# Two loads change queue and the second block of an LSTM's input is turned one unit later

## The diff under test

x's second block and the I and F columns of Wx are no longer loaded from ScalarE's queue but from SyncE's, in the order x's first block, Wx (four pieces), x's second block, Wh, and the loads of Wh no longer wait for Wx. TensorE turns x's second block after unit (0,0) and no longer ahead of it. ScalarE copies it to x_high after the gates of unit (0,0), to xT one unit later, and starts the G and O banks of the last unit one unit later. VectorE makes one piece of wx_low where it made x_low of the second block, and that x_low after the first H. The one filling matmul comes before unit (1,1) and no longer after unit (1,0), which is the same place in TensorE's order save for the steps around it.

```diff
--- before.py
+++ after.py
@@ -53,7 +53,7 @@
 ORDER = [G, O, I, F]
 
 WARM = 1
-FILL = [0, 0, 1, 0]
+FILL = 1
 BANK_ENDS = (O, F)
 
 LOW_FROM = 4
@@ -680,11 +680,11 @@
         @block.sync
         def _(sp):
             load_x(sp, 0)
-            for k in range(KD):
-                load_wx(sp, OG, k)
-
+            for half in (OG, IF):
+                for k in range(KD):
+                    load_wx(sp, half, k)
+            load_x(sp, 1)
             for k in range(C):
-                sp.wait_ge(wx_in[OG][KD - 1], 16)
                 load_wh(sp, k)
 
             sp_y(sp, main)
@@ -760,9 +760,6 @@
         def _(act):
             act.dma_start(b_rows[0:GATES * C, :], b_in_dram.rearrange("(r n) -> r n", n=P)).then_inc(b_in, 16)
             act.dma_start(b_rows[GATES * C:, :], h0.rearrange("(r n) -> r n", n=P)).then_inc(b_in, 16)
-            load_x(act, 1)
-            for k in range(KD):
-                load_wx(act, IF, k)
 
             nc.scalar.activation(spare[:, :], nc.const_aps.tensor(0.0, [P, 1], F32), ACT.Sigmoid)
             act_x_high(act, 0)
@@ -773,7 +770,6 @@
 
             act.wait_ge(z_started[1][1], 1)
             act_start_z(act, *UNITS[-1], [F], False)
-            act_x_high(act, 1)
 
             turns = [(m, b, c) for m in range(SWEEPS) for b, c in UNITS]
             for now, following in zip([None] + turns, turns + [None]):
@@ -785,8 +781,10 @@
                         act_x_squares(act, b)
                     if m == LOW_TO + 1 and c == 1:
                         act_wh_squares(act, b)
+                if now == turns[1]:
+                    act_start_z(act, *UNITS[-1], [G, O])
                 if not now:
-                    act_xT(act, 1)
+                    act_x_high(act, 1)
                 if now:
                     m, b, c = now
                     act_tanh_cell(act, main, m, b, c, m < CHEAP, m >= BY_TANH)
@@ -798,7 +796,7 @@
                     if now and now[0] == LOW_FIRST[k] and now[2] == 0:
                         act_low_H(act, now[1], k)
                 if following == turns[1]:
-                    act_start_z(act, *UNITS[-1], [G, O])
+                    act_xT(act, 1)
                 if following == turns[-1]:
                     act_wh_squares(act, 2)
             act_y(act, main, 0)
@@ -847,10 +845,11 @@
 
             product(0, 0, 0)
             scan(0, 0, 0)
-            dve_x_low(dve, 1)
+            dve_wx_low(dve, OG, 0)
             product(0, 0, 1)
             scan(0, 0, 1)
             h(0, 0, 0)
+            dve_x_low(dve, 1)
             dve_wh_round(dve, 0)
             dve_delta(dve, 0, 0, 0)
             dve_wh_round(dve, 1)
@@ -876,7 +875,7 @@
                     dve_delta(dve, *last)
                 if following:
                     dve_product(dve, main, *following, following[0] < CHEAP, following[0] >= BY_TANH)
-                if now in turns[4:12:2]:
+                if now in turns[6:12:2]:
                     dve_wx_low(dve, OG if m == 1 else IF, b)
                 if now == turns[12]:
                     for k in range(C):
@@ -952,12 +951,15 @@
             pe.wait_ge(xT_copied, 1)
             for _ in range(WARM):
                 pe_zeros(XT_BANK[:, 0:W])
-            pe_transpose_x(pe, 1)
             for b, c in UNITS:
-                if (b, c) == UNITS[2]:
-                    pe.wait_ge(x_high_made, BLOCKS)
+                if (b, c) == UNITS[1]:
+                    pe_transpose_x(pe, 1)
+                if (b, c) == UNITS[3]:
                     pe.wait_ge(xT_copied, BLOCKS)
                     pe_clear_z(pe, *UNITS[-1], z_cleared, [1])
+                    pe.wait_ge(main.gate_done[0][0], gates_by(1))
+                    for _ in range(FILL):
+                        pe_zeros(z_of(0, 0, G))
                 pe.wait_ge(x_high_made, b + 1)
                 pe.wait_ge(z_started[b][c], GATES)
                 for g in ORDER:
@@ -968,10 +970,6 @@
                                               start=False, stop=True, skip_group_check=True)
                     if g in BANK_ENDS:
                         mm.then_inc(main.z_ready[b][c], 1)
-
-                for _ in range(FILL[UNITS.index((b, c))]):
-                    pe.wait_ge(main.gate_done[0][0], gates_by(1))
-                    pe_zeros(z_of(0, 0, G))
 
             pe.wait_ge(starts_made, 5)
             for m in range(SWEEPS - 1):
```

## What the kernel has to compute

```python
# x (8, 512, 256), h0 (8, 256), Wx (256, 1024), Wh (256, 1024), b (1024,), all fp32
xW = jnp.einsum('ntd,dg->ntg', x, Wx) + b
c0 = jnp.zeros_like(h0)
def step(carry, xw_t):
    prev_h, prev_c = carry
    a = xw_t + prev_h @ Wh
    i = jax.nn.sigmoid(a[:, :Hd])
    f = jax.nn.sigmoid(a[:, Hd:2 * Hd])
    o = jax.nn.sigmoid(a[:, 2 * Hd:3 * Hd])
    g = jnp.tanh(a[:, 3 * Hd:])
    next_c = f * prev_c + i * g
    next_h = o * jnp.tanh(next_c)
    return ((next_h, next_c), next_h)
(_, _), hs = jax.lax.scan(step, (h0, c0), jnp.swapaxes(xW, 0, 1))
return x + jnp.swapaxes(hs, 0, 1)
```

## The kernel as it stood

| | us |
|---|---|
| time, median of 3 runs (lowest, highest) | 110.33 (109.98, 110.47) |
| profiled execution, its own time | 109.75 |
| its span on the slowest core (the 8 cores: 107.4 to 107.9) | 107.9 |
| VectorE (DVE) busy | 98.5 (91%) |
| TensorE (PE) busy | 85.9 (80%) |
| ScalarE (ACT) busy | 89.6 (83%) |
| Wx loads, two on SyncE's queue, issue to landing | 5.2 |
| Wx loads, two on ScalarE's queue, issue to landing | 6.9 |
| x's first block, issue to landing | 3.4 |
| x's second block, issue to landing | 4.9 |
| Wh loads, two, issue to landing | 5.7 |

### Profiler output for the unedited kernel

How to read it: one execution, slowest core, us unless ns; L and a number is a source line. 1 busy time by engine, 2 the same in 40 slices (tenths; PEclk the granted TensorE clock), 3 DMA queues, 4 the chain that set the end, 5 groups by cost and what they waited for, 6 DMA issues and landing times.

```text
span 107.9 us, 2014 instructions; the slowest of 8 cores (107.4 to 107.9 us)
## 1 busy us (share of the span) xinstructions
PE 85.9 (80%) x665; PEld 61.6 (57%) x665; DVE 98.5 (91%) x248; ACT 89.6 (83%) x225; POOL 4.1 (4%) x29
## 2 busy tenths in 40 slices
PE   5979875789888898888878898868778896669960
PEld 2345653656665575655766677545665684355750
DVE  0398699999999999999999999999999999998992
ACT  0596996988988798888999888989899999999830
POOL 7250000000000000000000000000000000000000
PEclk9999999999999999999999999999999999999997
DMA  1985800000000000000000000000000000000041
GB/s 46 269 191 166 270 32 0 9 3 0 0 0 0 0 6 0 0 0 0 0 6 0 3 0 0 0 0 6 0 3 0 0 0 0 6 0 0 0 163 35
DMA packets 1742, 3.27 MB, mean 30 GB/s; under 512 B 186, under 2 KB 708, under 8 KB 1732
## 3 DMA queue, kind: packets, MB, share of 16 engines
q1 hardware_dynamic: 1280, 2.36, 8.3%
q10 hardware_dynamic: 452, 0.79, 2.4%
HBM read 2.63 MB, written 0.52 MB: 29 GB/s over the span
## 4 chain that ended last, share of the span: by engine, by line
DVE 60%; ACT 19%; issue 12%; PE 4%; DMA 3%; ACTq 1%; DVEq 0%
DVE cell L505 21%; DVE product L493 8%; DVE H_int L517 7%; ACT gates L424 5%; ACT tanh_cell L445 4%; DVE H L521 4%; ACT gates L421 3%; DVE Z L480 3%; DMA b_rows<-h 3%; ACT forget L440 2%; DVE delta L546 2%; DVE delta L533 2%; ACT gates L430 2%; PE Z L967 2%; PE Z L299 2%
## 5 line engine op out<-in xcount | busy, mean ns | idle before, releaser
L299 PE MATMUL Z<-delta,wh_round 128*128 128x256 f16 x352 | 46.3, 274 | 12.8 <-DVE delta L546 3.9
L299 PEld LDWEIGHTS Z<-delta,wh_round 128*128 128x128 f16 x352 | 31.4, 98 | 26.2 <-DVE delta L533 8.1
L421 ACT ACTIVATE gates<-Z 128x256 f32<-128x256 f32 (+1 forms) x52 | 20.0, 384 | 2.5 <-PE Z L299 1.4
L505 DVE TENSOR_TENSOR_SCAN cell<-gates,cell,product 128x256 f32<-128x256 f16 (+1 forms) x20 | 14.9, 747 | 0.1
L427 ACT ACTIVATE gates<-Z 128x512 f16<-128x512 f32 x24 | 14.5, 605 | 0.5 <-PE Z L967 0.5
L493 DVE TENSOR_TENSOR product<-gates 128x256 f16<-128x256 f16 (+1 forms) x40 | 13.6, 339 | 1.3 <-ACT gates L427 1.2
L445 ACT ACTIVATE tanh<-cell 128x256 f16<-128x256 f32 x24 | 10.1, 421 | 5.2 <-DVE cell L505 4.2
L505 DVE TENSOR_TENSOR_SCAN cell<-gates,product 128x256 f32<-128x256 f16 (+1 forms) x20 | 13.7, 685 | 0.1
L430 ACT ACTIVATE gates<-Z 128x768 f32<-128x768 f32 x16 | 13.0, 811 | 0.0
L445 ACT ACTIVATE tanh_cell<-cell 128x256 f32<-128x256 f32 x28 | 11.7, 419 | 1.5 <-DVE cell L505 1.0
L517 DVE SCALAR_TENSOR_TENSOR H_int<-gates,tanh 128x256 int16<-128x256 f16 x24 | 9.8, 410 | 0.0
(11 more groups left out here) (95 smaller groups left out, 124.7 us busy)
## 6 DMA issues: line engine op xcount, KB each, us to landing
wh<-Wh SPq DMA_DIRECT2D x2, 512.0 KB, 5.7
wx<-Wx SPq DMA_DIRECT2D x2, 256.0 KB, 5.2
wx<-Wx ACTq DMA_DIRECT2D x2, 256.0 KB, 6.9
x_rows<-x SPq DMA_DIRECT2D x1, 256.0 KB, 3.4
x_rows<-x ACTq DMA_DIRECT2D x1, 256.0 KB, 4.9
out<-y_rows SPq DMA_DIRECT2D x1, 256.0 KB, 3.0
out<-y_rows SPq DMA_DIRECT2D x2, 128.0 KB, 2.0
b_rows<-b ACTq DMA_DIRECT2D x1, 4.0 KB
```

The costliest lines, as they stand in the source:

```text
L299: mm = nc.tensor.matmul(z_of(b, target, g), gate_w(w, k, g, target), moved, start=False, stop=True, skip_group_check=True)
L421: nc.scalar.activation(gate_of(tiles, b, c, G), z_of(b, c, G), ACT.Tanh, scale=DOWN).then_inc(s.gate_done[b][c], 1)
L505: nc.vector.tensor_tensor_scan(out=cell[c][:, t], data0=kept, data1=(product_16 if cheap else product)[c][:, t], initial=start, op0=ALU.mu ...
```

## Timing with the edit

The kernel now needs 1.7% more time.

The changed kernel takes 111.98 us (median of 6 executions, 111.79 to 112.61) against 110.35 us before (6 executions, 109.89 to 110.47). The ratio is 1.0166, with a 95% interval of 1.0144 to 1.0188. It is slower by 1.63 us in the medians.

A forecast was written before the change was run, and what follows sets the result against it. VectorE was taken to bound the kernel. Delayed gates 0.56 us, moved x_low +0.6 and removed wx_low -0.6 summed to about 0.6 us of loss, with the loads worth about nothing: 111.0 us, range 109.8 to 112.0.

The forecast's parts named there:

- VectorE bounds the kernel, and the loss lies ahead of sweep 1: Whole kernel: VectorE busy 91% of the span, almost gapless from 4.8 us; the cost lies between first unit and sweep 1.
- The turn delays the gates of unit (0,1) by 0.56 us: Behind unit (0,0): turn ends near 12.10 us, ScalarE's copy near 12.70, gates of unit (0,1) at 13.75, not 13.19.
- The new order of loads is worth about nothing: Loads at the start: Wx is there when wanted and Wh comes without a visible wait, so sooner loading saves about nothing.
- x_low into the dense stretch, one wx_low out of it: +0.6 and -0.6: VectorE: second block's x_low leaves a gap for a dense stretch, +0.6 us; one wx_low at 20.56 fills that gap, -0.6.
- The way to the other side: Kernel start: bias lands sooner, VectorE starts sooner, late second blocks no longer hold unit (0,0); 0.8 us earlier gives 109.5.

## Looking back

### Why the prediction was right in direction and too small

The prediction was 111.0 us, with a range of 109.8 to 112.0. The kernel took 111.98 us, at the very end of the range, and the loss against 110.35 us was 1.63 us where some 0.6 had been summed. Two steps of the sum failed: the delay of the gates of unit (0,1) behind the turn was put at 0.56 us and measured 1.03 on most cores, and the new order of loads was put at nothing and cost 0.5. The main cause of the loss is the place of the turn of x's second block: behind unit (0,0) TensorE holds unit (0,1) back. With the changed order of the work and the old loads the kernel took 111.25 us (1.0092 of before), and with the same order but the turn put back ahead of unit (0,0) 110.25 us (1.0018). That is 1.0 us for one step. The rest is the wait of Wh's loads that was dropped: with it alone put back, the mean of the eight cores' spans (the mean span) fell by 0.5 us, from 109.3 to 108.7, which is that of the old loads.

**VectorE bounds the kernel, and the loss lies ahead of sweep 1.** Right for the work that moved: VectorE was busy 98.7 us after and 98.5 before, and no gap is new behind 16.5 us. "Almost without a gap from 4.8 us on" was too much, since VectorE stood idle for 1.2 us ahead of its first product in the kernel before too. And the prediction put all of the cost between the first unit and sweep 1, while a part lies ahead of that, in the middle of unit (0,0), where VectorE waits for Wx.

**The turn delays the gates of unit (0,1) by 0.56 us.** This step had the right place and the wrong path; measured are 1.03 us on most cores. It followed the turn, then ScalarE's copy, then the gates, and left out the matmuls of unit (0,1), which are issued behind the turn as well. On core 5 of the changed kernel ScalarE had made its copy and waited 0.47 us more for these matmuls. The 8 of them took 1.72 us on the slowest core, where 8 equal ones take 1.05 us later in the kernel before. VectorE's second product (the first operation on the gates of unit (0,1)) came 2.56 us after the first where it had been 1.53. On core 4 of the changed kernel, where units (0,1) and (1,0) took 2.02 us for 16 matmuls and not 2.9 to 3.6, it came 1.89 us after, so the turn alone costs 0.36 us and the slow matmuls behind it 0.67. The turn alone is under the predicted 0.56 since its row of 1.06 us begins some 0.2 us before unit (0,0)'s row ends, and only 0.85 us of it stand in the chain. In the kernel before those matmuls were slow too on two cores (3.57 us for the first 16 on cores 3 and 6), but the cost was only 0.18 us (a distance of 1.71 and not 1.53), since they followed unit (0,0) at once and ended hardly later than ScalarE's earlier work. Moving the turn changed how much a slow TensorE costs, and also opened the pause of 1.1 us ahead of unit (0,0) in which the turn had stood. With the changed order, the old loads and a second filling matmul (on zeros, it only keeps TensorE busy) in that pause the mean span fell from 108.8 to 108.25 us, so by more than half of the 0.9 us that the place of the turn costs in mean spans.

**The new order of loads is worth about nothing.** Wrong. The step asked whether a load is waited for in the kernel before, found no wait, and took that as room. It did not ask what the loads set free would do to those still under way. The dropped wait lets 1 MB of Wh in beside Wx, and the last of the four pieces of Wx then took up to 7.7 us from issue to landing, and 6.3 with the wait put back (core 2 in both); seven of eight cores waited 0.34 to 1.44 us for it. In the kernel before the room was no more than a few tenths: one core waited 0.21 us already. With the wait dropped in the kernel before and nothing else changed, the time was 113.64 us, 3.4 us more. The queue itself costs nothing that these runs resolve: with all loads on SyncE's queue and Wh waiting for Wx, the mean span (108.7 us) is that of the same work with the loads on the old queues (108.8).

**x_low into the dense stretch, one wx_low out of it: +0.6 and -0.6.** Nearly held: measured are +0.59 and -0.47 us, by the times of VectorE's products. With the turn put back and the old loads, these moves and those on ScalarE are left, and the mean span was 0.1 us over before. The moves on ScalarE cost nothing that this resolves.

**The way to the other side: the bias lands sooner and VectorE starts sooner.** VectorE did not start sooner. VectorE's bank starts began at 4.31 us on five of eight cores after, and at 4.31 or 4.32 on six of eight before; on one core after they began at 5.37.

### What to carry to other kernels

Work on an engine that stands idle ahead of the critical step is free only there; moved behind that step it is paid as far as others wait for it, and whatever is issued behind it is delayed as well, so follow each engine that feeds the next step and not only one. A wait on a load that looks needless may be a throttle: before it is dropped, ask which transfer still under way shares the DMA engines with the one set free, and how much room its reader has. When the time is the slowest core's and single cores are struck by late loads or a fall of the clock, the mean of the cores' spans separates causes that the time alone blurs.

### What the runs showed of the hardware

TensorE's pace in the first microseconds isn't what the record of its clock says. With the changed order of the work and the loads of the kernel before, core 5 showed a fall that is on record. Its stretches (us from the start; length, busy us of PE and PEld with counts, DVE, ACT, POOL, granted clock, DMA share, GB/s):

```profile
8.80:10.70 1.90, 1.88 (x10) 1.31 (x11) 1.24 (x3) 0.38 (x1) 0.00 (x0) 1.00 1.13 315
...
16.50:18.50 2.00, 1.93 (x10) 1.36 (x11) 1.93 (x6) 0.99 (x4) 0.00 (x0) 0.52 0.00 0
```

and its matmuls:

```profile
8.82 1.87 PE L972 MATMUL Z<-x_high,wx_high 128*128 128x256 f16 x8 [1.12 <-DVE wx_high L552]
...
15.01 0.38 PE L279 MATMUL Z<-nothing 1*128 1x512 bf16 x1 [0.86 <-ACT xT L415]
15.32 0.70 PE L275 MATMUL Z<-zeros 128*128 128x256 f32 x2
16.57 1.86 PE L972 MATMUL Z<-x_high,wx_high 128*128 128x256 f16 x8 [0.56 <-issue]
```

Unit (1,1) took 1.86 us in a stretch with a granted clock of 0.52, so at the lower level (1.2 GHz) for nearly all of it, and takes 1.03 us on the cores where the clock stayed at 1.00 (2.4 GHz). TensorE had stood idle for 0.86 and 0.56 us just before; but core 1 of the same execution had stood idle for 0.88 and 0.55 us there, and its clock stayed at 1.00, so the idle time alone doesn't tell the two apart. Core 5 was the slowest of the eight, with 109.7 us against 107.9 to 109.1. Unit (0,0) took the same 1.87 us, yet the record says 1.00 there. By its matmuls it ran at the lower level, and that the record misses this is worked out from the pace, not seen. The Trainium skill, "TensorE: Matmul & The Clock Gate", section "Seeing it yourself", warns that the trace's clock events have been observed to be unreliable; these rows agree. So ahead of the first recorded change of the clock, the pace of equal matmuls is to be read and not the clock's column.
